# Edge counts of a four-layer graph network: a two-level search in place of one-hot matmuls, and layer 0's first gathers behind the row scatters

**Trace summary.** The page is one execution under the profiler, slowest core; times in us unless marked ns, Lnnn a source line. Parts: engine busy times, 40 slices in busy tenths (PEclk is TensorE's granted clock), DMA queues, the critical chain, the costliest instruction groups (busy, mean ns, idle before and its releaser), DMA issues.

```text
span 9110.9 us, 89783 instructions
## 1 busy us (share of the span) xinstructions
PE 5586.7 (61%) x20680; PEld 3605.8 (40%) x20680; DVE 3713.0 (41%) x3278; ACT 2472.3 (27%) x5619; POOL 6530.7 (72%) x6871
## 2 busy tenths in 40 slices
PE   3438877878813333333317777777753888888883
PEld 3426666666612222222202222222222666666662
DVE  9935555555542222222242222222223555555553
ACT  0013333333312222222221111111111444444441
POOL 2077777777767777777767777777777777777776
PEclk9996677676655555555555555555555889999996
DMA  5024444444442222222222222222212333333332
GB/s 213 1 73 99 98 99 98 99 99 99 95 46 61 61 60 60 61 61 61 60 42 48 50 50 49 48 50 50 50 39 50 92 91 93 92 92 92 92 92 48
DMA packets 1055157, 662.73 MB, mean 73 GB/s; under 512 B 648044, under 2 KB 962786, under 8 KB 1054950
## 3 DMA queue, kind: packets, MB, share of 16 engines
q1 hardware_dynamic: 819232, 449.81, 18.0%
q0 software_dynamic: 219520, 169.88, 11.9%
q10 hardware_dynamic: 16326, 42.31, 1.2%
HBM read 448.48 MB, written 212.90 MB: 73 GB/s over the span
## 4 chain that ended last, share of the span: by engine, by line
POOL 70%; issue 24%; DVE 3%; DMA 1%; PE 1%; DVEq 0%; ACTq 0%; ACT 0%; POOLq 0%; SPq 0%
POOL G L432 64%; POOL R L443 4%; POOL first_rows L413 2%; DVE high_hot L755 2%; DVE low_hot L755 0%; DMA ex<-ex_row 0%; DMA G<-table,idx 0%; PE pO L652 0%; PE pT L613 0%; ACTq L460 0%; PE pH L627 0%; DVEq L755 0%; DVE h L719 0%; DMA prefix<-O 0%; DMA R<-prefix,last_edge 0%
## 5 line engine op out<-in xcount | busy, mean ns | idle before, releaser
L432 POOL DMA_INDIRECT G<-table,idx x6272 | 5939.9, 947 | 1987.7 <-issue 1909.1
L613 PE MATMUL pT<-ident,G 128*112 128x128 f32 (+2 forms) x6272 | 1441.1, 375 | 2965.0 <-ACT G L534 1431.1
L613 PEld LDWEIGHTS pT<-ident,G 128*112 128x112 f32 (+2 forms) x6272 | 868.0, 165 | 3458.0 <-issue 3409.3
L846 DVE TENSOR_TENSOR_SCAN S<-mask_f,S,pH 128x512 f32<-128x512 bf16 (+1 forms) x1176 | 1501.4, 1277 | 1506.5 <-PE pH L631 1471.6
L830 DVE TENSOR_TENSOR_SCAN K<-mask_f,K,pT 48x512 f32<-48x512 bf16 x784 | 1007.9, 1286 | 1973.1 <-PE pT L613 1932.1
L652 PEld LDWEIGHTS pO<-w,S 128*128 128x128 f32 x6272 | 1600.1, 327 | 517.6 <-issue 467.1
L652 PE MATMUL pO<-w,S 128*128 128x48 f32 x6272 | 1457.4, 387 | 0.5 <-ACT O L542 0.5
L509 ACT ACTIVATE K<-pT 48x512 f32<-48x512 f32 x1176 | 693.1, 589 | 1858.7 <-PE pT L613 1840.6
L542 ACT ACTIVATE O<-pO 128x192 f32<-128x192 f32 (+1 forms) x1568 | 518.9, 331 | 2282.4 <-PE pO L654 1487.4
L627 PE MATMUL pH<-K,w 128*128 128x512 f32 (+1 forms) x1568 | 1118.1, 804 | 2.0 <-ACT K L509 1.5
L846 DVE TENSOR_TENSOR_SCAN S<-mask_f,S,pT 49x512 f32<-49x512 f32 x392 | 498.6, 1272 | 1467.8 <-PE pT L613 1467.5
(11 more groups left out here) (103 smaller groups left out, 1596.3 us busy)
## 6 DMA issues: line engine op xcount, KB each, us to landing
prefix<-O SPq DMA_DIRECT2D x588, 192.0 KB
G<-table,idx POOLq DMA_INDIRECT x6272
mask_f<-same_row SPq DMA_DIRECT2D x392, 256.0 KB
G<-first_rows SPq DMA_DIRECT2D x784, 96.0 KB
mask_f<-decay_row SPq DMA_DIRECT2D x196, 196.0 KB
prefix<-O SPq DMA_DIRECT2D x196, 196.0 KB
first_rows<-zeros ACTq DMA_DIRECT2D x14, 2688.0 KB, 8.4
K<-in_ea_dram SPq DMA_DIRECT2D x588, 64.0 KB, 2.2
```

The costliest lines, as they stand in the source:

```text
L432: pool.indirect_dma_start(G[:, slot, j, 0:widths[l]], None, table[l], bass.IndirectOffsetOnAxis(ap=idx[:, n, j:j + 1], axis=0))\
L613: last = pe.transpose(o[0:rows_T, :, j], G[:, c.slot, j, 0:rows_T], ident[:, :])
L846: dve.tensor_tensor_scan(S[r, c.slot % 4, :], mask_of(c, r), data, S[r, (c.slot - 1) % 4, CHUNK - 1:CHUNK], op0, op1)\
```

**Old kernel.**

| | us |
|---|---|
| median of 3 runs | 9112.58 |
| the profiled execution | 9112.64 |
| its span, first to last instruction | 9110.9 |
| POOL busy in the span | 6530.7 (72%) |
| PE busy | 5586.7 (61%) |
| DVE busy | 3713.0 (41%) |
| ACT busy | 2472.3 (27%) |

**Computes.**

```python
h = jnp.maximum(_layernorm(x, axis=-1), 0.0)
x = x + _L0_gnn_ref(h, edge_index, edge_attr_32, ...)   # relu([h_dst, h_src, ea] @ W1 + b1) @ W2 + b2, segment_sum
h = jnp.maximum(_layernorm(x, axis=-1), 0.0)
x = x + _L1_gnn_ref(h, edge_weight1, src, dst)          # softmax over the edges of a node, weighted sum, elu
h = jnp.maximum(_layernorm(x, axis=-1), 0.0)
x = x + _L2_gnn_ref(h, theta, phi, src, dst)            # segment_max
h = jnp.maximum(_layernorm(x, axis=-1), 0.0)
x = x + _L3_gnn_ref(h, edge_index, edge_attr_16, ...)   # three-layer MLP, mean over the edges of a node
```

**Modification.** It replaces the one-hot count by a search and moves POOL's scatters ahead of all gathers of layer 0.

- The host passes `bound`, every 256th entry of the sorted `dst` (784 numbers, the last of each block of 256 edges). SP loads it onto all partitions, ahead of `x`.
- For each of 99 columns (node p*98 - 1 + c) ACT computes Sign(node + 0.5 - bound) over the 784 bounds and sums it with the accumulator output; DVE turns the sum into the number of the block in which the node's edges end (`find_blocks`, three instructions for nine columns).
- POOL gathers that block of `dst` for each partition, 256 integers, with an indirect DMA (99 in all, a ring of 8 buffers). DVE counts its entries that are not above the node (`count_in_blocks`, one instruction each, main output to an unused PSUM bank, sum to `below`).
- These run in STEPS = 11 steps of nine columns. The 14 layernorms are laid between them, two in a step (steps 0 to 6, each finished one step later), as are the 14 transfers of zeros, of which two may be in flight.
- Seven DVE instructions behind the last count give `first_edge`, without a hop through DRAM.
- POOL waits for `places_made` and `rows_zeroed` before chunk 0 in place of chunk 8, so its order is: 99 block gathers, 98 scatters, then all 1568 gathers of layer 0.
- ACT's weight loads, its load of `e_w` and the mask rows go behind the zeros.

```diff
 # POOL
+            for c in range(B + 1):
+                if c % SEARCH_STEP == 0:
+                    pool.wait_ge(blocks_found, c // SEARCH_STEP + 1)
+                if c >= SEARCH_RING:
+                    pool.wait_ge(block_counted, c - SEARCH_RING + 1)
+                pool.indirect_dma_start(block_dst[:, c % SEARCH_RING, :], None, dst_blocks,
+                                        bass.IndirectOffsetOnAxis(ap=block_idx[:, c:c + 1], axis=0))\
+                    .then_inc(block_in[c % SEARCH_RING], 16)
...
-                    if l == 0 and n == RING:
+                    if l == 0 and n == 0:
                         pool.wait_ge(places_made, 1)
-                        pool.wait_ge(rows_zeroed, 16 * (EC // 16 // ZERO_STEP))
+                        for i in range(2):
+                            pool.wait_ge(rows_zeroed[i], 16 * ((ZEROS // ZERO_STEP + 1 - i) // 2))
                         for q in range(NQ):
                             scatter(0, q)
 # ACT
+            def zero(n):
+                if n >= ZEROS // ZERO_STEP:
+                    return
+                if n >= 2:
+                    act.wait_ge(rows_zeroed[n % 2], 16 * (n // 2))
+                act.dma_start(zero_view[:, n * ZERO_STEP:(n + 1) * ZERO_STEP, :],
...
+            zero(0)
+            act.wait_ge(search_set, 1)
+            for g in range(STEPS):
+                for c in range(g * SEARCH_STEP, (g + 1) * SEARCH_STEP):
+                    if c >= 2:
+                        act.wait_ge(signs_summed, c - 1)
+                    act.activation(sign[:, c % 2, :], bound[:, :], ACT.Sign, bias=node_half[:, c:c + 1], scale=-1.0,
+                                   accum_out=sign_sum[:, c:c + 1]).then_inc(signs_summed, 1)
+                zero(g + 1)
+                for q in range(2 * g - 2, min(2 * g, NQ)):
+                    if q >= 0:
+                        sqrt_var(0, q)
 # DVE
+            def find_blocks(g):
+                cs = slice(g * SEARCH_STEP, (g + 1) * SEARCH_STEP)
+                dve.wait_ge(signs_summed, (g + 1) * SEARCH_STEP)
+                link(dve.tensor_scalar(block_id[:, cs], sign_sum[:, cs], 0.5, BOUNDS / 2, ALU.mult, ALU.add))
+                link(dve.tensor_scalar(block_id[:, cs], block_id[:, cs], BOUNDS - 1.0, None, ALU.min))
+                dve.tensor_copy(block_idx[:, cs], block_id[:, cs]).then_inc(blocks_found, 1)
+            def count_in_blocks(g):
+                for c in range(g * SEARCH_STEP, (g + 1) * SEARCH_STEP):
+                    dve.wait_ge(block_in[c % SEARCH_RING], 16 * (c // SEARCH_RING + 1))
...
+                    dve.tensor_scalar(pH1[c % 2][:, 0:SEARCH_BLOCK], block_dst[:, c % SEARCH_RING, :],
+                                      node_id[:, c:c + 1], 0.0, ALU.is_le, ALU.add, accum_out=below[:, c:c + 1])\
+                       .then_inc(block_counted, 1)
+            for g in range(STEPS):
+                find_blocks(g)
+                for q in range(2 * g - 2, min(2 * g, NQ)):
+                    if q >= 0:
+                        finish_norm(0, q)
+                for q in range(2 * g, min(2 * g + 2, NQ)):
...
+                    layernorm(0, q)
...
+                if g:
+                    count_in_blocks(g - 1)
+            count_in_blocks(STEPS - 1)
```

More of the change, by code:

```diff
@@ L39 @@
 NODE_BLOCKS = 7
-COUNT_COLS = 32
+SEARCH_BLOCK = 256
+SEARCH_STEP = 9
+SEARCH_RING = 8
 BIG = 3.0e38
@@ L125, in build @@
         h = sb("h", [P, B, D + 1])
-        end = sb("end", [P, B])
+        ends = sb("ends", [P, B + 1])
         count = sb("count", [P, B])
@@ L165, in build @@
         carry = sb("carry", [P, 1])
[L167 to L175, removed]
+        bound_i = sb("bound_i", [P, BOUNDS], i32)
+        bound = sb("bound", [P, BOUNDS])
+        sign = sb("sign", [P, 2, BOUNDS], bf16)
+        node_id_i = sb("node_id_i", [P, B + 1], i32)
+        node_id = sb("node_id", [P, B + 1])
+        node_half = sb("node_half", [P, B + 1])
+        sign_sum = sb("sign_sum", [P, B + 1])
+        block_id = sb("block_id", [P, B + 1])
+        block_idx = sb("block_idx", [P, B + 1], i32)
+        block_dst = sb("block_dst", [P, SEARCH_RING, SEARCH_BLOCK], i32)
+        below = sb("below", [P, B + 1])
         idx = sb("idx", [P, NCH, TJ], i32)
@@ L202, in build @@
         zeros_set = sem("zeros_set")
-        rows_zeroed = sem("rows_zeroed")
+        rows_zeroed = [sem(f"rows_zeroed{i}") for i in range(2)]
         ident_set = sem("ident_set")
@@ L207, in build @@
         G_zeroed = sem("G_zeroed")
[L208 to L214, removed]
+        bounds_in = sem("bounds_in")
+        search_set = sem("search_set")
+        signs_summed = sem("signs_summed")
+        blocks_found = sem("blocks_found")
+        block_in = [sem(f"block_in{i}") for i in range(SEARCH_RING)]
+        block_counted = sem("block_counted")
         same_made = sem("same_made")
@@ L456, in sqrt_var @@
                    .then_inc(sd_made[v], 1)
+            zero_view = first_rows[0:E, :].rearrange("(p r q) d -> p r (q d)", p=P, q=16)
+            def zero(n):
[4 more added lines that the diff above has]
+                act.dma_start(zero_view[:, n * ZERO_STEP:(n + 1) * ZERO_STEP, :],
+                              zeros[:, :].rearrange("p (o q) -> p o q", o=1).to_broadcast([P, ZERO_STEP, 16 * D]))\
+                   .then_inc(rows_zeroed[n % 2], 16)
+            act.wait_ge(zeros_set, 1)
+            zero(0)
[10 more added lines that the diff above has]
+                        sqrt_var(0, q)
+            for n in range(STEPS + 1, ZEROS // ZERO_STEP):
+                zero(n)
+            act.wait_ge(same_made, 2)
+            act.dma_start(same_row.rearrange("(p c) -> p c", p=P), e_half[:, :]).then_inc(same_stored, 16)
+            act.dma_start(restart_row.rearrange("(p c) -> p c", p=P), e_half2[:, :]).then_inc(same_stored, 16)
             act.dma_start(e_w[:, :], w_in.rearrange("(p c) -> p c", p=P)).then_inc(w_edge_in, 16)
@@ L460, in _ @@
                 act.dma_start(part, data).then_inc(weights_in, 16)
-            for q in range(NQ):
-                sqrt_var(0, q)
-            act.wait_ge(same_made, 2)
-            act.dma_start(same_row.rearrange("(p c) -> p c", p=P), e_half[:, :]).then_inc(same_stored, 16)
-            act.dma_start(restart_row.rearrange("(p c) -> p c", p=P), e_half2[:, :]).then_inc(same_stored, 16)
[L468 to L481, removed]
             act.wait_ge(carry_made, 1)
@@ L564, in _ @@
         def _(pe):
[L566 to L591, removed]
+            pe.wait_ge(ident_done, 1)
             pe.wait_ge(G_zeroed, 1)
@@ L696, in _ @@
             dve.memset(zeros[:, :], 0.0).then_inc(zeros_set, 1)
+            dve.wait_ge(node_id_set, 1)
+            link(dve.tensor_copy(node_id[:, :], node_id_i[:, :]))
+            link(dve.tensor_scalar(node_half[:, :], node_id[:, :], 0.5, None, ALU.add))
+            dve.wait_ge(bounds_in, 16)
+            dve.tensor_copy(bound[:, :], bound_i[:, :]).then_inc(search_set, 1)
             link(dve.memset(eps[:, :], 1e-5))
@@ L720, in finish_norm @@
                                          ALU.max, ALU.mult).then_inc(h_made[v], 1)
[L722 to L733, removed]
@@ L743, in _ @@
[L743 to L757, removed]
-                            ids[:, cols].rearrange("p (k o) -> p k o", o=1).to_broadcast([P, HALF, width]),
-                            ALU.is_equal)
-                    last.then_inc(hot_made, 1)
@@ L762, in _ @@
-            steps = EC // COUNT_COLS
-            one_hots(0, True)
-            with dve.Fori(1, steps) as i:
-                one_hots(i, False)
-            dve.wait_ge(hot_counted, 2 * steps)
-            link(dve.tensor_copy(counts[:, 0, :], pO[0][0:HI, 0:LO]))
-            dve.tensor_reduce(row_total[:, :], counts[:, 0, :], AX, ALU.add).then_inc(totals_made, 1)
-            link(dve.memset(low_hot[:, 0, :], 1.0))
-            dve.wait_ge(totals_summed, 1)
-            link(dve.tensor_copy(row_total[:, :], pO[1][0:HI, 0:1]))
@@ L777, in _ @@
+            count_in_blocks(STEPS - 1)
+            dve.wait_ge(block_counted, B + 1)
+            link(dve.scalar_tensor_tensor(ends[:, :], block_id[:, :], float(SEARCH_BLOCK), below[:, :],
+                                          ALU.mult, ALU.add))
+            end, start = ends[:, 1:B + 1], ends[:, 0:B]
+            link(dve.tensor_tensor(count[:, :], end, start, ALU.subtract))
             link(dve.tensor_scalar(filled[:, :], count[:, :], 0.0, None, ALU.is_gt))
+            link(dve.tensor_scalar(node_id[:, :], node_id[:, :], float(E), None, ALU.add))
@@ L778, in _ @@
+            link(dve.tensor_tensor(node_tmp[:, :], start, node_id[:, 1:B + 1], ALU.subtract))
+            link(dve.tensor_tensor(node_tmp[:, :], node_tmp[:, :], filled[:, :], ALU.mult))
+            dve.tensor_tensor(first_edge[:, :], node_tmp[:, :], node_id[:, 1:B + 1], ALU.add).then_inc(places_made, 1)
             link(dve.tensor_scalar(empty[:, :], filled[:, :], -1.0, 1.0, ALU.mult, ALU.add))
```

(9 more changed lines are left out.)

40 lines of the change are left out of this document (20 added, 20 removed).

**After the run.** New time over old: 0.9728, so faster.

| | before | after |
|---|---|---|
| median of 8 runs, us | 9111.17 (9108.94 to 9113.16) | 8862.99 (8861.01 to 8864.55) |
| the profiled execution | 9112.64 | 8861.86 |
| its span | 9110.9 | 8860.1 |
| ratio of the runs | | 0.9728, 95% interval 0.9717 to 0.9738 |

A forecast was written before the change was run, and what follows sets the result against it. POOL's indirect DMAs were taken as the bound, DVE for setup. Moving the first scatter from 454.5 to 163, less 33.7 us for 32 uncovered gathers, gains 257.8: 9112.6 - 257.8 = 8854.8, say 8855 us, range 8832 to 8895.

The forecast's parts named there:

- S: Start of POOL's first scatter, 454.5 us in the kernel before, forecast at 163 (148 to 185).
- Begin: Start of the search: ACT starts at about 6, nine Signs take 9.0, first block numbers at 15.7 us.
- Block gathers: POOL's 99 gathers of 1024-byte rows in the search: 1.25 us each, 123.8 us in all, ending at 139.5.
- The slower rival: Rival on block gathers: POOL paid by byte, 5.3 us each, S = 547, 9239 us; chance 0.02.
- The ring: Search steps with norms: gathers wait for counts to free buffers, 12.4 us a step; 7 us more, plus 7 for loaded landings.
- Stretched gathers: Block gathers in the search slowed beside DVE's norms, whose instructions have two SBUF inputs: 4 us.
- The end: After the last block gather: landing 2.4, a count 0.5, seven DVE instructions 2.0; 5 us in all.
- Zeros at 155 to 170: Setup's 14 zero transfers, awaited by POOL: done at 155 to 170 us, with 153 as the floor.
- The rival in which the zeros come last: Rival on setup: the zero transfers set S at 188 to 205, total 8880 to 8897 us; chance 0.12.
- The port: Rival in the search: DVE's counts stop POOL as one-hots do, gathers take 1.95, S = 215, 8907 us; chance 0.08.
- Tables, clock: Rivals: Sign and Sqrt share no table, 8858 or 8875 us; PE granted 0.50 throughout layer 0, 9049 us, chance 0.03.
- What was moved: Setup work put later at no cost: softmax chain covered by some 85 us, stores of h ending 195 us before needed.

The follow-up runs named there:

- the run with the move alone: Kernel before with only the scatters put ahead of chunk 0's gathers, one-hot counts kept: 9158.71 us against 9125.36, ratio 1.0037.
- The run with quiet queues: Changed kernel with all 14 zero transfers put behind the last Sign: 8928.89 us.
- the version with 14 buffers and the later wait: Changed kernel with 14 block buffers instead of 8 and POOL's wait for the stores of h put behind the scatters: 8851.88 us, ratio 0.9708.
- the run of the search alone: Changed kernel with the 32 gathers of chunks 0 to 7 put back ahead of the scatters: 8876.3 us against 9125.36, ratio 0.9726.

**Why the prediction was right, and the step that was mis-sized.**

- *POOL's stream is the bound; chunk 8 begins at S + 172.9.* Measured 173.8 (133.5 us for the 98 scatters, of which seven are stretched by 9 us in all, as seven were before; then 0.3 and 40.0). The price of 33.7 us for 32 gathers: 33.4 in the run with the move alone. Behind the search it is not the move that costs it, as taking the move back gains only 1.7.
- *Begin, 15.7.* Measured 15.8. Signs 0.93 each with the accumulator read beside the next one (1.0 forecast). The Trainium skill, "ScalarE: Activation LUTs", section "What ACT_TABLE_LOAD costs", gives 280 ns + 0.833 ns an element for such an instruction, an estimate of 933 ns for 784: the trace agrees to the nanosecond.
- *Block gathers, 1.25 each whatever their width.* Median 0.946 + 0.30. The slower rival, POOL paid by byte, falls: 1024 bytes a row cost what 192 do.
- *The ring.* Forecast 14 us of waits (7 for the loop, 7 for load). Measured: from 15.8 to the end of the last gather at 161.8 are 146.0 us; 99 x 0.946 = 93.7 and 98 gaps of 0.30 = 29.4 leave 22.9, of which 3.7 are stretched gathers (97.4 - 93.7; 4 forecast) and 19.2 waits. This is the step that was mis-sized, by 5 us. The prediction took a landing 1 us above the quiet 2.4, counted from the gather's end, where the trace has 7.1 from its issue, about 6.2 from its end: the loop took 14.6 us (32.99 to 47.60, and twice more) in place of 12.4 plus 1. And in step 1 it left out that DVE waits for ACT, so the first loop had 7.0 us of wait in place of 1.
- *Stretched gathers.* Forecast 4 us beside the norms, measured 3.7, in part by luck: 1.9 of them stand beside norms. The other 1.8 are two gathers at 145.3 and 148.0 (2.39 and 1.28 us) beside the edge masks (L752 to L754), which the prediction had left out.
- *The end.* Forecast 5 us from the last gather to the first scatter, measured 9.0: again the landing, 5.4 us from the gather's end to the last count, then 2.5 for that count and the seven instructions, 1.0 to the scatter.
- Sum: 15.8 + 123.1 + 19.2 + 3.7 + 9.0 = 170.8 against 139.5 + 14 + 4 + 5 = 162.5. The run with quiet queues shows that 12 us of the search hang on the zeros.
- *Zeros at 155 to 170.* The last was issued at 140.7 and landed 17.3 us later, at 158.0, before the counts. The rival in which the zeros come last did not happen in the changed kernel; it did in the version with 14 buffers and the later wait. What that rival says of ACT, whose waits for zeros would hold up the square roots, did happen once, for 1.6 us in step 1.
- The prediction found no row for a gather beside the zeros and took a value near the quiet end of bounds of 0 and 6 us above 2.4. The rates of the earlier trace rows (slices at 390 GB/s with a single zero transfer in flight) against its own sum of 151 us of transfers in 163 spoke for the other end. The Trainium skill, "DMA: Bandwidth & Descriptors", section "Issuing engines are not separate DMA queues", says that transfers run on the same 16 engines and interleave, whoever issues them; the trace agrees: 3.0 us without the zeros, 7.1 with them.
- *The port.* Forecast chance 0.08, and it fell, but the reason given was wrong: the PSUM output is not needed. What stretches POOL in these traces are instructions with two SBUF inputs: the second scatter took 3.82 us as the scan over 1568 elements ran from 172.2 to 175.6. A `tensor_scalar` with one SBUF input does it too, where it runs at 1568 numbers in 0.98 us. The version with 14 buffers and the later wait shows one beside a scatter that would take 0.97:

```profile
157.22 1.39 POOL L413 DMA_INDIRECT first_rows<-h,first_edge  x1 [0.31 <-issue]
...
157.52 0.98 DVE L778 TENSOR_SCALAR e_tmp<-e_start 128x1568 f32<-128x1568 f32 x1 [4.55 <-DMA e_w<-in_w_dram]
```

- *Tables, clock.* No load between Sign and Sqrt after the first Sqrt; layer 0 at a granted clock of 0.67 against 0.68 before.
- *What was moved.* `decay_row` is stored at 206.7, the last scatter at 303.2: 97 us of cover, 85 forecast. For the stores of `h` the prediction counted 195 us until the first gather needs them. But POOL's wait for them stands ahead of the scatters, so their cover was much shorter, and with 14 buffers they set S.

**What to carry to other kernels.**

Price work by the stream that ends the kernel: 32 gathers cost nothing beside a DVE-bound stretch and 33 us once it is gone. When a change packs transfers into a window of nearly their own length, take the landing of a small gather from the loaded case, about three times the quiet one here, and give its ring the buffers for it. And look at every wait in front of a long stream for transfers that it doesn't need: in the run with 14 buffers the small stores landed last, 34 us behind their issue.

**What the runs showed of the hardware that was not expected.**

- Small stores can land very late beside large ones: with 14 buffers and the DMA engines at a share of 1.04 the 168 KB stores of h took 34.3 us to land, the issuing queue itself 9.5 us for one, while the 128-row gathers stayed at 7.1. In the changed kernel, at a share of 1.02, the same stores took 11.1 us. What makes this difference was not looked into.
- POOL's beat is not quite constant: in layer 0, from 1000 to 2000 us, a gather and its gap took 1.2485 us in the profiled changed kernel (802 gathers in 1001.3 us) and 1.2504 in the run of the search alone (801 in 1001.6). Over 6272 gathers that is 12 us, about the size of the difference between 9111 and 9125 us of the unchanged kernel on two occasions; whether its beat differed between those was not measured. What makes it was not looked into.
- A POOL instruction can hold up DVE as well: the conversion of 99 integers (L694) took 3.16 us at 1.6, beside POOL's 3.08 us memset of G, where 98 cost 0.21 before, with no memset beside them. Both run from 1.6 to 4.7 in the run of every version with the search; no run takes them apart. It cost nothing here, as the bounds landed at 5.7.
